# Another scale for the up matrices of a two-layer block with experts: one sum of squares in place of column norms

**Trace summary.** One profiled execution on the slowest core, in us unless ns is written; L12 is line 12 of the kernel. 1 busy time (PEld: TensorE's weight loads), 2 busy tenths in 40 slices (PEclk: granted clock), 3 DMA queues, 4 the chain that ended last, 5 costly groups with the idle time before them and its releaser, 6 DMA issues.

```text
span 674.3 us, 11781 instructions
## 1 busy us (share of the span) xinstructions
PE 646.2 (96%) x3787; PEld 425.8 (63%) x3788; DVE 411.5 (61%) x770; ACT 267.8 (40%) x407; POOL 190.4 (28%) x246
## 2 busy tenths in 40 slices
PE   8999999999999999999999999999999999999991
PEld 7777677677776756665665656666556666666650
DVE  5998987988998756677677676333333323333330
ACT  4463643554442435466757764211111111111110
POOL 5210230231103334111211211244344444444321
PEclk9999999999999999999999999999999999999995
DMA  7741014413426697586886332578989887779742
GB/s 229 284 152 32 16 51 124 139 48 76 135 72 195 189 216 205 138 186 164 182 181 163 51 69 48 110 116 139 134 140 123 138 134 134 135 132 138 132 62 40
DMA packets 110836, 86.89 MB, mean 129 GB/s; under 512 B 79728, under 2 KB 85872, under 8 KB 110800
## 3 DMA queue, kind: packets, MB, share of 16 engines
q1 hardware_dynamic: 88848, 43.94, 28.9%
q0 software_dynamic: 12736, 29.50, 25.3%
q10 hardware_dynamic: 9216, 12.98, 6.2%
HBM read 44.45 MB, written 23.33 MB: 101 GB/s over the span
## 4 chain that ended last, share of the span: by engine, by line
PE 54%; DMA 13%; DVE 5%; issue 3%; SPq 1%; POOL 0%; ACT 0%; POOLq 0%; ACTq 0%; DVEq 0%
PE ps_y L565 15%; PE ps_g L565 13%; PE ps_u L565 13%; DMA out_dram<-y_job,job_tok 9%; PE ring L408 8%; PE turn_h L585 2%; DMA x_in<-x_job 2%; DMA x_job<-xn_scratch,job_tok 1%; PE ps_norm L425 1%; SPq L802 1%; DMA xg_odd<-xn_hl 1%; DVE routed L1506 1%; DMA out_dram<-x 1%; DVE den L1381 0%; PE ps_den L489 0%
## 5 line engine op out<-in xcount | busy, mean ns | idle before, releaser
L1167 ACT CAST hidT<-turn_h 128x384 f16<-128x384 f32 x71 | 33.9, 478 | 173.1 <-PE turn_h L585 167.3
L1022 POOL DMA_INDIRECT out_dram<-y_job,job_tok x39 | 61.7, 1583 | 99.8 <-DVE y_job L1789 51.8
L565 PE MATMUL ps_y<-routed,hidT 128*128 x351 | 83.3, 383 | 1.3 <-DVE hidT L1442 1.3
L565 PE MATMUL ps_g<-routed,x_in 128*128 x468 | 82.6, 313 | 1.6 <-DMA x_in<-x_job 1.6
L408 PE MATMUL ring<-xnT_h,wq_h 128*128 128x512 f32 x188 | 76.6, 408 | 2.7 <-DVE wq_l L1325 1.4
L565 PE MATMUL ps_u<-routed,x_in 128*128 x468 | 76.2, 312 | 0.0
L1449 DVE SCALAR_TENSOR_TENSOR hid<-ps_u,job_hid,silu 128x352 f32<-128x352 f32 x39 | 22.8, 584 | 85.6 <-PE ps_u L565 76.7
L408 PE MATMUL ring<-xnT_h,wq_l 128*128 128x512 f32 x188 | 74.4, 396 | 0.0
L408 PE MATMUL ring<-xnT_l,wq_h 128*128 128x512 f32 x188 | 74.1, 394 | 0.0
L565 PE MATMUL ps_y<-shared,hidT 128*128 128x512 f16 x288 | 67.4, 379 | 1.5 <-DVE hidT L1442 1.4
L565 PE MATMUL ps_g<-shared,x_in 128*128 128x352 f16 x384 | 67.4, 313 | 0.0
(11 more groups left out here) (253 smaller groups left out, 1078.9 us busy)
## 6 DMA issues: line engine op xcount, KB each, us to landing
x_res<-in_L_attn_x_dram SPq DMA_DIRECT2D x20, 256.0 KB, 3.4
routed<-in_L_ffn_w_gate_dram ACTq DMA_DIRECT2D x6, 704.0 KB, 4.8
routed<-in_L_ffn_w_up_dram ACTq DMA_DIRECT2D x6, 704.0 KB, 6.6
out_dram<-x SPq DMA_DIRECT2D x16, 256.0 KB, 3.5
xn_scratch<-xn_hl SPq DMA_DIRECT2D x16, 256.0 KB, 2.6
out_dram<-y_job POOLq DMA_DIRECT2D x16, 256.0 KB
x_in<-in_L_attn_x_dram SPq DMA_DIRECT2D x12, 256.0 KB, 3.4
routed<-in_L_ffn_w_down_dram ACTq DMA_DIRECT2D x6, 512.0 KB, 8.0
```

The source lines that it names most:

```text
L565: ins = pe.matmul(ps, a[i][:, k, :], w(j, k), start=(start and q == 0), stop=(stop and q == len(steps) - 1))
L1022: pool.indirect_dma_start(out[:, :], bass.IndirectOffsetOnAxis(job_tok[:, r:r + 1], 0), y_job[:, b, :], None, compute_op=ALU.add).then_inc ...
L1167: act.copy(hidT[:, 0], turn_h[:, 0:FC, :]).then_inc(s["hidTh_s"], 1)
```

**Starting point.**

| what | value |
|---|---|
| median of 3 runs | 674.31 us |
| the profiled execution's own time | 676.39 us |
| its span in the trace | 674.3 us |
| TensorE matmul busy | 646.2 us (96%) |
| VectorE busy | 411.5 us (61%) |
| ScalarE busy | 267.8 us (40%) |
| 30 to 110 us (attention with the shared pieces): TensorE busy | 78.35 of 80 us |
| 250 to 412 us (shared units with the routed pieces): TensorE busy | 160.85 of 162 us |
| the same stretch: VectorE, ScalarE busy | 114.79, 102.61 us |
| 412 to 674 us (the jobs): TensorE busy | 245.86 of 262 us |
| fold of 128x704 bf16 on VectorE, 20 times | 518 ns median |
| maximum over 352 columns / over 1 column | 512 ns median / 146 ns least |
| square of 128x1408 on ScalarE | 1377 ns median |
| the added sums of a row (accumulator read), 8 times | 186 ns median |

**Computes.**

```python
g = silu(einsum('td,edh->teh', x, w_gate)) * einsum('td,edh->teh', x, w_up)
routed = einsum('teh,ehd,te->td', g, w_down, comb)
shared = silu(x @ sw_gate) * (x @ sw_up) @ sw_down
out = x_before + routed + shared
```

**Change tried.** An up piece now goes the way of a down piece: its square adds up the rows, VectorE casts 128 sums, TensorE runs one matmul of one column, and the maximum is over one element. Gate pieces stay as they were. The tile of row sums gets one column for each of the 30 pieces, and the counts of the routing share the memory of the scores.

```diff
-        row_sum = sb("row_sum", [P, SETS, HALVES])
-        row_sum_h = sb("row_sum_h", [P, SETS, HALVES], BF16)
+        PIECES = 3 * (HALVES + E)
+        row_sum = sb("row_sum", [P, PIECES])
+        row_sum_h = sb("row_sum_h", [P, PIECES], BF16)
...
-        count = esb("count", [P, E, NT])
+
+        count = score[:, :, :].rearrange("p t e -> p (t e)").rearrange("p (e t) -> p e t", e=E)
...
+        by_columns = lambda m: pieces[m][1] == 0
+
         def norms_of(m):
-            n = 1 if pieces[m][1] == 2 else pieces[m][3].shape[1] // 4
+            n = pieces[m][3].shape[1] // 4 if by_columns(m) else 1
...
-                if kind == 2:
-                    pe.matmul(norms_of(m), ones_h[:, :], row_sum_h[:, x, h:h + 1], start=True, stop=True)\
+                if not by_columns(m):
+                    pe.matmul(norms_of(m), ones_h[:, :], row_sum_h[:, m:m + 1], start=True, stop=True)\
...
-                if kind == 2:
-                    act.activation(squares[:, 0:w.shape[1]], w, ACT.Square, accum_out=row_sum[:, x, h:h + 1])\
+                if not by_columns(m):
+                    act.activation(squares[:, 0:w.shape[1]], w, ACT.Square, accum_out=row_sum[:, m:m + 1])\
...
-                if kind == 2:
-                    dve.tensor_copy(row_sum_h[:, x, h:h + 1], row_sum[:, x, h:h + 1]).then_inc(s["fold_s"], 1)
+                if not by_columns(m):
+                    dve.tensor_copy(row_sum_h[:, m:m + 1], row_sum[:, m:m + 1]).then_inc(s["fold_s"], 1)
```

More of the change, by code:

```diff
@@ L297, in split_pieces @@
             return [SHARED_PIECES + 3 * e + i for e in range(E) for i in range(3) if split_unit(e) + i == u]
+        assert len(pieces) == PIECES
+        by_columns = lambda m: pieces[m][1] == 0
         def norms_of(m):
-            n = 1 if pieces[m][1] == 2 else pieces[m][3].shape[1] // 4
+            n = pieces[m][3].shape[1] // 4 if by_columns(m) else 1
             return ps_gate[:, P:P + n] if m < SHARED_PIECES else ps_norm[:, 0:n]
@@ L417, in column_norms @@
                     pe.wait_ge(s["max_s"], m)
-                x, kind, h = pieces[m][0:3]
-                if kind == 2:
-                    pe.matmul(norms_of(m), ones_h[:, :], row_sum_h[:, x, h:h + 1], start=True, stop=True)\
+                if not by_columns(m):
+                    pe.matmul(norms_of(m), ones_h[:, :], row_sum_h[:, m:m + 1], start=True, stop=True)\
                         .then_inc(s["norm_mm"], 1)
```

**Predicted.** The prediction took TensorE to bound the kernel where the change acts: 2.7 us from the norms' matmuls plus 0.3 us of fold waits, 3.0 us in sum, give 671.3 us, 8 times in 10 between 669.4 and 673.4 us.

**Effect.** The edit hardly moved the run time (-0.3%).

The changed kernel takes 670.88 us (median of 14 runs, 668.0 to 672.45), the kernel before 672.39 us beside it (14 runs, 670.88 to 676.15): the medians differ by 1.5 us. The ratio of the runs is 0.997, 95% interval 0.9956 to 0.9984, which stands for 2.0 us less (672.39 times 0.003), between 1.1 and 3.0 us. The two profiled spans, 674.3 and 670.2 us, differ by 4.1 us, and most of that surplus turns out to be chance.

The account below looks back on a forecast made before the run.

Parts of the forecast that it names:

- TensorE's own time, 0.27 us in each of 10 pieces, is all on the path: Norms of 8 routed and 2 shared up pieces: one matmul for two gives back 0.27 us each, 2.7 us in all.
- half of the 0.7 us of waits for the fold belongs to up pieces, so 0.3 us more goes: TensorE's waits for a norm's fold: about half are at up pieces; a cast replacing the fold removes another 0.3 us.
- The first term: TensorE's own time in the up norms: 0.27 us for each of 10 pieces, 2.7 us in all.
- ScalarE's added read of 0.19 us, one for each up matrix, is off the path: ScalarE's accumulator read behind each up piece's square: 0.19 us more each, off the path that sets the end.
- The strongest way to the other side: ScalarE's 10 reads delay casts and silus, TensorE waits in full, the matmul gain is lost: about 676.2 us; no own chance.

Follow-up runs that it names:

- A second comparison: The changed kernel run again with no edit, against the kernel before: ratio 1.0012 (0.9987 to 1.0038), median 673.72 us beside 674.38 us.
- the four others: Changed kernel again (ratio to before 1.0012), it with up matmuls back (0.9995), it with fold and wide maximum back (0.9983), kernel before plus row sums (1.0003).

**Why the prediction was right in its direction and too high in its size.**

The prediction was 671.3 us, 3.0 us less than the 674.31 us it started from. The kernel now takes 670.88 us against 672.39 us beside it: the medians differ by 1.5 us, and the ratio of 0.997 (0.9956 to 0.9984) stands for 2.0 us, the forecast gain lying at that interval's far end. A second comparison, noisier, gave 1.0012 (0.9987 to 1.0038) and does not show the gain. That 671.3 us lies within 0.4 us of the measured time is partly luck: the median it started from was 1.9 us above the one measured beside the changed kernel, and 3.0 us less than that one would have been 669.4.

**The main cause.** TensorE bounds most of the stretch in which the routed matrices are made, and a norm of an up matrix takes 0.03 us of its order in place of 0.30. In five of eight experts just this came back, read from the norm of the gate matrix to that of the down matrix: 12.79 to 12.55 us in the first, and 50.07 to 48.97 us in four more together, 1.34 us in all. With the two matmuls put back on TensorE alone, exactly these five took 0.30 us more each, and the rest took nothing more. A second cause adds 0.72 us in two experts (25.85 to 25.13 us), where VectorE's fold was the last thing that TensorE waited for: with fold and wide maximum put back on VectorE beside the new cast and narrow maximum, these two lost 1.11 us, ahead of the up norm; of the six others, five lost 0.02 us together, and the first lost 0.51, where VectorE's choice of experts now came too late for TensorE. From before to after the remaining expert, the sixth, lost 0.09 us. The sum is 1.97 us, and the stretch on TensorE from first to last routed norm shrank from 144.05 to 142.09 us. The stretch with the two shared up matrices shrank by a further 0.5 us. That comes near the forecast of two times 0.27 by luck: it is the first one's matmuls and 0.20 us of a wait for the second one's fold, while the second one's matmuls gave nothing.

**Step: TensorE's own time, 0.27 us in each of 10 pieces, is all on the path.** This is the step that failed. The price was right (0.24 to 0.28 us where TensorE was the bound); the count was not. In three of eight routed pieces TensorE does not bound the unit: it goes on to wait for the transposed hidden tile. With the matmuls put back, one such unit took 2.23 us from the up product to the down product, and without them 2.24 us. The second shared piece is a fourth: TensorE goes on to wait 0.42 us for VectorE's part of the attention, and from its norm to the next it is 11.80 us with the matmuls put back and 11.81 without. So 6 of 10 pieces gave their matmuls back, about 1.6 us in place of 2.7 (an estimate: the 1.34 us above and 0.27 for the first shared piece).

**Step: half of the 0.7 us of waits for the fold belongs to up pieces, so 0.3 us more goes.** This term was too small. All three waits belonged to up pieces, those of the very three experts where TensorE does not bound, and all three went; the wait of 0.20 us in the shared pieces, which the prediction did not count, went too. But the matmuls' gain and the waits' gain were added as if both came in full in the same units. In two of the three, both together gave 0.36 us each, and the fold alone accounts for it, since the matmuls put back cost nothing there. In the third they gave nothing: a wait of 0.34 us for the fold became one of 0.80 us for the transposed hidden tile. TensorE's waits for norms and for this tile went from 1.0 us (0.7 and 0.3) to 1.2 us. For the routed part the forecast was 8 times 0.27 plus 0.3, 2.5 us; the trace gave 1.96. The first term came out 1.1 us too large over all 10 pieces and this one too small, and the two errors partly cancel.

**Step: ScalarE's added read of 0.19 us, one for each up matrix, is off the path.** Nearly so. With the row sums added alone to the kernel before, the stretch of the routed norms grew by 0.22 us: 0.10 us in the first expert, 0.09 us in the sixth. In the sixth it sets the time: from the norm of its gate matrix to that of its down matrix all kernels with the sums have 13.43 us, within 0.01, and the one without 13.34. The strongest way to the other side, in which each read would cost TensorE its gain, did not come about.

**What stays open.** Between the shared and the routed pieces lies a stretch of 140.48 us before and 140.86 us after, in both of two profiles, with no changed instruction in it. After, TensorE waits there 0.7 to 0.8 us for a hidden tile of a shared unit, which it did not before; the other kernels have 140.07 to 140.90 us there, and no run isolates it. And 0.3 us of the difference in run time lies outside the profiled span, as the last section tells. The whole kernel's gain of 2.0 us rests on the first comparison; what two profiles of the changed kernel show alike, to 0.01 us, is the 1.96 us of the routed stretch.

**What to carry to other kernels.**

An engine that is 99% busy in a stretch is still not the bound of each unit in it. List the few units in which it waits, and count its savings only in the others; in the waiting units a saving is worth no more than the gap to the chain that comes in second.

When an effect is as large as the scatter of head and tail, cut the trace at operations on the bounding engine around the change. Here the cut stretch repeated to 0.01 us, while whole runs of one kernel lay over 4 us apart.

**What the runs showed of the hardware.**

The read of ScalarE's accumulator is an instruction of its own of 0.19 us, but it begins ahead of the modelled end of its square (359.65 plus 1.36 is 361.01, the read begins at 360.92) and delays the next instruction by 0.09 us. The Trainium skill, "ScalarE: Activation LUTs", section "What ACT_TABLE_LOAD costs", says that ACTIVATEs in a row overlap by some 93 ns. The trace agrees: before, the instruction behind the square starts 1.27 us after it (361.05 less 359.78), while the square lasts 1.36 us, and the read overlaps its square by the same 0.09 us.

The last product, nine matmuls behind 1.26 us in which TensorE waited, took 3.23 us in the profile of before and 2.11 us in that of after. The stretches of before, from 658 to 660 and 660 to 662 us (busy us of each engine, then granted clock, DMA share, GB/s):

```profile
658.00:660.00 2.00, 1.81 (x7) 0.76 (x8) 0.03 (x1) 0.00 (x0) 0.22 (x1) 0.76 0.13 23
660.00:662.00 2.00, 1.42 (x4) 0.23 (x2) 0.54 (x1) 0.00 (x0) 1.33 (x1) 0.50 0.14 13
```

The same of after:

```profile
658.00:660.00 2.00, 1.47 (x7) 0.49 (x5) 0.49 (x1) 0.00 (x0) 0.00 (x0) 1.00 0.88 122
660.00:662.00 2.00, 0.00 (x0) 0.00 (x0) 0.26 (x1) 0.00 (x0) 0.98 (x1) 1.00 0.00 0
```

Before, the granted clock fell to 0.50 (1.2 of 2.4 GHz) during the product; after, it stayed at 1.00 until the product was done. The wait ahead of it is the same 1.26 us in both. That is 1.1 us of the tail's difference, and no instruction of the change lies there. It is not all of the scatter: in a second profile of the changed kernel the product again took 2.11 us, and the tail was 2.3 us longer than in the first.

A run's time exceeds its span by 2.08 us on the mean for the kernel before (35 runs) and by 1.78 to 1.79 us for each of the four others run beside it. The kernel that adds up the rows of the up matrices and keeps all of the old work shows the smaller number too. What the 0.3 us are was not found.
